# A transformer block on eight cores: the feed-forward network in pairs of chunks, with one bank for gates and one for ups

**Profiler page.** One profiled execution on the slowest core, in us unless ns is written; L12 is line 12 of the kernel. 1 busy time (PEld: TensorE's weight loads), 2 busy tenths in 40 slices (PEclk: granted clock), 3 DMA queues, 4 the chain that ended last, 5 costly groups with the idle time before them and its releaser, 6 DMA issues.

```text
span 140.2 us, 3405 instructions; the slowest of 8 cores (137.0 to 140.2 us)
## 1 busy us (share of the span) xinstructions
PE 128.6 (92%) x1182; PEld 102.7 (73%) x1182; DVE 101.6 (73%) x281; ACT 80.8 (58%) x196; POOL 56.4 (40%) x73
## 2 busy tenths in 40 slices
PE   6995599999789999999998999999999999995992
PEld 5794499887678976946875777798677787775791
DVE  6237877779999989896869898579978915424432
ACT  7475837786422277747238777467567466773400
POOL 5274207979099054730046395242210000005930
PEclk9999779999999999999999999999999999999999
DMA  5899123700353292043686034500000000491111
GB/s 66 205 266 313 77 65 78 180 19 5 112 157 73 73 224 52 2 117 90 143 213 131 0 115 108 124 2 2 0 5 0 2 10 2 110 230 41 37 37 37
DMA packets 6961, 12.34 MB, mean 88 GB/s; under 512 B 747, under 2 KB 5153, under 8 KB 6177
## 3 DMA queue, kind: packets, MB, share of 16 engines
q1 hardware_dynamic: 6736, 12.05, 33.8%
q10 hardware_dynamic: 209, 0.09, 0.3%
HBM read 9.91 MB, written 2.15 MB: 86 GB/s over the span
## 4 chain that ended last, share of the span: by engine, by line
PE 62%; DVE 14%; DMA 12%; issue 5%; SPq 3%; ACT 3%; DVEq 0%; ACTq 0%
PE gu_bank L462 14%; PE y_bank L621 11%; PE pv_bank L567 9%; PE v_bank L541 9%; PE a_bank L531 8%; DMA out<-result 6%; DMA xin<-x 6%; DVE neg_max L876 5%; PE v_bank L462 3%; DVE act L890 2%; PE a_bank L520 2%; DVE hidden_u L898 2%; PE v_bank L594 1%; PE y_bank L471 1%; ACT tanh L756 1%
## 5 line engine op out<-in xcount | busy, mean ns | idle before, releaser
L735 ACT ACTIVATE probs<-a_bank 128x512 f32<-128x512 f32 x64 | 36.8, 598 | 21.3 <-PE a_bank L531 19.9
L876 DVE TENSOR_REDUCE neg_max<-v_bank 128x2 f32<-128x512 f32 x64 | 42.9, 684 | 4.7 <-PE v_bank L541 4.4
L977 POOL TENSOR_TENSOR hidden<-hidden_u,gates_b 128x256 f32<-128x256 f32 x40 | 28.2, 733 | 37.2 <-DMA gates_b<-gates_dram 25.5
L541 PE MATMUL v_bank<-rows 123*128 123x256 bf16 x128 | 24.8, 275 | 2.3 <-DVE neg_max L876 1.3
L462 PE MATMUL gu_bank<-xnT_high,weights_high 128*128 128x256 f32 x80 | 26.0, 325 | 0.2 <-DVE hidden_u L898 0.2
L756 ACT ACTIVATE tanh<-gu_bank 128x256 f32<-128x256 f32 x40 | 15.3, 384 | 17.1 <-PE gu_bank L462 16.2
L621 PE MATMUL y_bank<-const,hidden 128*128 128x128 f32 x160 | 23.5, 276 | 1.4 <-DVE partial L906 1.4
L531 PE MATMUL a_bank<-rows 125*128 125x256 bf16 x128 | 23.5, 274 | 0.3 <-ACT probs L735 0.2
L462 PE MATMUL gu_bank<-xnT_low,weights_high 128*128 128x256 f32 x80 | 22.9, 287 | 0.0
L462 PE MATMUL gu_bank<-xnT_high,weights_low 128*128 128x256 f32 x80 | 22.7, 284 | 0.0
L621 PEld LDWEIGHTS y_bank<-const,hidden 128*128 128x128 f32 x160 | 20.5, 191 | 2.6 <-DVE partial L906 1.9
(11 more groups left out here) (86 smaller groups left out, 164.7 us busy)
## 6 DMA issues: line engine op xcount, KB each, us to landing
gates_b<-gates_dram SPq DMA_DIRECT2D x6, 576.0 KB, 7.7
const<-consts SPq DMA_DIRECT2D x6, 256.0 KB, 8.6
parts_dram<-parts SPq DMA_DIRECT2D x4, 384.0 KB, 2.8
rows<-parts_dram SPq DMA_DIRECT2D x8, 192.0 KB
rows<-parts_dram SPq DMA_DIRECT2D x4, 256.0 KB
const<-consts SPq DMA_DIRECT2D x1, 704.0 KB, 9.4
rows<-parts_dram SPq DMA_DIRECT2D x4, 128.0 KB
out<-result SPq DMA_DIRECT2D x4, 128.0 KB, 1.7
```

The source lines that it names most:

```text
L541: last = mm(dst[:, t * S:(t + 1) * S], qrows[b % DEPTH][0:SCAN_ROWS, s, t * P:(t + 1) * P], krows[b % DEPTH][0:SCAN_ROWS, s, :], start=Tru ...
L735: act_fn(probs[:, s % PB, :, :], src[:, :].rearrange("p (t s) -> p t s", t=T), ACT.Exp, scale=SCALE).then_inc(a_free, 1)
L876: v.tensor_reduce(neg_max[:, half, :, at], src[:, :].rearrange("p (t k) -> p t k", t=T), AX_X, ALU.max, negate=True).then_inc(v_free, 1)
L977: g.tensor_tensor(hidden[:, ch, :], hidden_u[:, n % HU, :], gates_b[b % DEPTH][:, min(ch, PAIRS), :], ALU.mult).then_inc(hidden_done, 1)
```

**Timings so far.**

| | before |
|---|---|
| time, median of 3 (lowest to highest) | 142.1 us (141.83 to 144.12) |
| profiled execution, its time | 141.95 us |
| its span on the slowest core | 140.2 us |
| TensorE products, busy | 128.6 us (92%) |
| TensorE weight loads, busy | 102.7 us (73%) |
| VectorE, busy | 101.6 us (73%) |
| ScalarE, busy | 80.8 us (58%) |
| GpSimd, busy | 56.4 us (40%) |

**Reference program.**

```python
xn = _layernorm(x, axis=-1)
x = x + attention(xn, wq, wk, wv, wo) + ffn(xn, ...)

# attention: 16 heads of 8, rotary embedding on q and k
scores = jnp.einsum('bqhd,bkhd->bhqk', xq, xk) / np.sqrt(hd)
probs = jax.nn.softmax(scores, axis=-1)
out = jnp.einsum('bhqk,bkhd->bqhd', probs, xv)
out = out.reshape(B, S, nh * hd) @ wo.T

# ffn: 16 experts of 64 hidden units, the best 2 for each token; one shared expert of 256
g = jnp.einsum('td,ehd->teh', xt, We_gate)
u = jnp.einsum('td,ehd->teh', xt, We_up)
y_all = jnp.einsum('teh,edh->ted', jax.nn.silu(g) * u, We_down)
y = the two chosen experts' outputs, weighted by their renormalized gates
shared = (jax.nn.silu(xt @ Ws_gate.T) * (xt @ Ws_up.T)) @ Ws_down.T
y = y + jax.nn.sigmoid(xt @ Wsg.T) * shared
```

**Modification.** The network works on pairs of chunks ("duos"), 20 in place of 40 chunks. The gate values of a duo (512 columns) fill one bank, `gate_bank`, and its up values another, `up_bank`; the two banks of before each held gate and up of one chunk. tanh, `act`, `hidden_u` and the gating product on GpSimd work on 512 columns each. `gate` and `up` are separate steps of TensorE, each with its own wait. `hidden_u` has 5 buffers of a duo (before 12 of a chunk), and `hidden` lies in the storage of the network's unsplit weights. The row maxima of a half of the heads are turned by one transpose (16 rows of 128) in place of two (8 rows of 256). The two products with `wo` of a sequence share one bank and one addition. All tables of times are new, and with them the order of steps on every engine.

```diff
+DUO = 2
+DUOS = CHUNKS // DUO
+NCH = B * DUOS
-NORM_AT = (-116.94, -57.96, -26.44, -16.76)
...
+NORM_AT = (-130.42, -66.0, -33.52, -9.4)
+PREP_AT = (-63.58, -34.61, -1.9, 20.53)
+GATE_AT = (-56.15, -19.46, 4.38, 53.27)
...
@@ steps_of_pe
-        for t in range(T):
-            add(TAIL_AT[b] + TAIL_OFF[2 + t], "wo", b, t)
+        add(TAIL_AT[b] + TAIL_OFF[2], "wo", b)
...
     for n in range(NCH):
+        add(GATE_FILL_AT[n], "gate", n)
         add(UP_AT[n], "up", n)
         add(DOWN_AT[n], "down", n)
@@ buffers
-        neg_max = sb("neg_max", [P, HALVES, T, HALF_HEADS])
-        shift = sb("shift", [HALF_HEADS, HALVES, SHIFT_ROWS, S], BF16)
-        PB, HU = 8, 12
+        neg_max = sb("neg_max", [P, HALVES, HALF_HEADS, T])
+        shift = sb("shift", [HALF_HEADS * T, HALVES, SHIFT_ROWS, P], BF16)
+        PB, HU = 8, 5
...
-        tanh = sb("tanh", [P, 2, S])
-        act = sb("act", [P, 2, S])
-        hidden_u = sb("hidden_u", [P, HU, S])
-        hidden = sb("hidden", [P, CHUNKS, S])
+        tanh = sb("tanh", [P, 2, DUO * S])
+        act = sb("act", [P, 2, DUO * S])
+        hidden_u = sb("hidden_u", [P, HU, DUO * S])
+        hidden = c("wgu").rearrange("p (n s) -> p n s", n=DUOS)
...
-        gu_bank = [bank(f"gu_bank{i}") for i in range(2)]
+        gate_bank, up_bank = bank("gate_bank"), bank("up_bank")
@@ send_shift
-            eng.dma_start(qrows[b % DEPTH][SCAN_ROWS + r:SCAN_ROWS + r + 1, half * HALF_HEADS:(half + 1) * HALF_HEADS, :],
-                          shift[:, half, r, :]).then_inc(shift_loaded[b][half], 16)
+            to = qrows[b % DEPTH][SCAN_ROWS + r:SCAN_ROWS + r + 1, half * HALF_HEADS:(half + 1) * HALF_HEADS, :]
+            eng.dma_start(to.rearrange("r h (t c) -> r (h t) c", t=T), shift[:, half, r, :])\
+                .then_inc(shift_loaded[b][half], 16)
@@ tensor
-                    for t in range(T):
-                        last = nc.tensor.transpose(dst[0:HALF_HEADS, t * P:(t + 1) * P], neg_max[:, half, t, :], ident)
-                    last.then_inc(v_filled, 1)
+                    nc.tensor.transpose(dst[0:HALF_HEADS * T, 0:P], neg_max[:, half, :, :].rearrange("p h t -> p (h t)"),
+                                        ident).then_inc(v_filled, 1)
...
-                elif name == "up":
+                elif name in ("gate", "up"):
                     (n,) = index
...
-                    if n > 1:
-                        pe.wait_ge(hidden_u_done, n - 1)
-                    for g in range(2):
-                        last = project(gu_bank[n % 2][:, g * S:(g + 1) * S], [w[:, ch, g, :] for w in wgu],
+                    if name == "gate":
...
+                        if n > 0:
+                            pe.wait_ge(act_done, n)
+                        dst, g, filled = gate_bank, 0, gate_filled
+                    else:
+                        if n > 0:
+                            pe.wait_ge(hidden_u_done, n)
+                        dst, g, filled = up_bank, 1, up_filled
+                    for c_ in range(DUO):
+                        last = project(dst[:, c_ * S:(c_ + 1) * S], [w[:, DUO * duo + c_, g, :] for w in wgu],
                                        [part[:, b, :] for part in xnT])
-                    last.then_inc(gu_filled, 1)
+                    last.then_inc(filled, 1)
@@ scalar
-                    act_fn(tanh[:, n % 2, :], gu_bank[n % 2][:, 0:S], ACT.Tanh, scale=0.5).then_inc(tanh_done, 1)
+                    act_fn(tanh[:, n % 2, :], gate_bank[:, :], ACT.Tanh, scale=0.5).then_inc(tanh_done, 1)
@@ vector
-                                           in1=gu_bank[n % 2][:, 0:S], op0=ALU.add, op1=ALU.mult)\
+                                           in1=gate_bank[:, :], op0=ALU.add, op1=ALU.mult)\
...
-                    v.tensor_tensor(hidden_u[:, n % HU, :], act[:, n % 2, :], gu_bank[n % 2][:, S:2 * S],
+                    v.tensor_tensor(hidden_u[:, n % HU, :], act[:, n % 2, :], up_bank[:, :],
                                     ALU.mult).then_inc(hidden_u_done, 1)
@@ gpsimd
-                    g.tensor_tensor(hidden[:, ch, :], hidden_u[:, n % HU, :], gates_b[b % DEPTH][:, min(ch, PAIRS), :],
-                                    ALU.mult).then_inc(hidden_done, 1)
...
+                    g.tensor_tensor(hidden[:, duo, :].rearrange("p (c s) -> p c s", c=DUO),
+                                    hidden_u[:, n % HU, :].rearrange("p (c s) -> p c s", c=DUO), by, ALU.mult)\
+                        .then_inc(hidden_done, 1)
```

More of the change, by code:

```diff
@@ new lines @@
+DUOS = CHUNKS // DUO
[3 more added lines that the diff above has]
+GATE_AT = (-56.15, -19.46, 4.38, 53.27)
+SCAN_AT = (-10.11, 11.94, 33.41, 53.87)
+MAIN_AT = (13.41, 33.1, 54.18, 76.98)
+TAIL_AT = (13.33, 42.76, 72.85, 126.64)
+SCAN_STEP = (1.15, 1.05, 0.79, 1.2)
+MAIN_STEP = (0.81, 0.76, 1.13, 2.11)
+GATE_FILL_AT = (-51.48, -36.23, -19.84, -15.79, -12.53, -8.22, -2.62, 1.24, 11.66, 18.1, 24.21, 33.96, 42.76,
+                45.89, 55.64, 60.72, 73.93, 82.23, 85.62, 100.79)
@@ new lines @@
+UP_AT = (-48.15, -27.11, -18.96, -14.75, -11.21, -5.44, 4.29, 14.51, 21.42, 28.58, 36.92, 40.44, 46.85, 56.71,
+         63.96, 79.23, 82.34, 91.16, 99.5, 112.89)
+TANH_LAG = 0.77
+DOWN_AT = (-13.14, -1.54, 6.45, 7.92, 12.95, 31.87, 35.86, 53.1, 53.44, 57.98, 62.83, 68.11, 85.43, 93.6,
+           97.7, 110.26, 135.91, 147.03, 162.14, 175.73)
+ACT_LAG = 1.99
+HIDDEN_LAG = 2.43
+GATED_LEAD = 14.89
+PARTIAL_LAG = 0.77
+ROUND_AT = (-91.32, -60.92, -42.3, -57.72, -27.95)
+SPLIT_AT = (-116.62, -58.86, -42.04, -31.59, -24.64)
@@ new lines @@
+PAD_AT = (-95.46, -147.63, -81.89, -18.04, -150.3, 24.4)
+WARM_AT = (-124.74, -84.98, -64.32, -122.21, -15.97, -94.62, -67.84, -80.13)
+NORM_OFF = (-31.82, -16.48, -0.61, 5.62, 12.52, -0.51)
+GATING_OFF = (-11.7, -0.13, 0.72, 0.53, 4.2, 5.55, 7.25, 9.86, 13.01)
+PREP_OFF = (-3.97, -3.72, -5.91)
+PARTS_OFF = (3.16, 11.69, 13.47, 16.77, 14.86)
+STORE_OFF = (-2.42, 7.4)
+GATES_OFF = (12.43, 28.01, 27.51, 39.83, 32.74, 40.97)
+MAX_OFF = (3.74, 3.71, 4.83, -11.55)
+SEND_GATES = 18.34
+PV_OFF = (2.78, 3.28)
@@ L135, in steps_of_pe @@
+TAIL_OFF = (18.99, 48.98, 64.97, 52.67)
 def steps_of_pe():
@@ L200, in steps_of_act @@
     steps = [(at + 0.3, step) for step, at in A_FILLS.items()]
-    steps += [(UP_AT[n] + 0.35, ("tanh", n)) for n in range(NCH)]
+    steps += [(GATE_FILL_AT[n] + TANH_LAG, ("tanh", n)) for n in range(NCH)]
     steps += [(ROUND_AT[i], ("round", i)) for i in range(WGU_PIECES)]
@@ L223, in steps_of_dve @@
     for n in range(NCH):
-        steps.append((UP_AT[n] + ACT_LAG, ("act", n)))
+        steps.append((GATE_FILL_AT[n] + ACT_LAG, ("act", n)))
         steps.append((UP_AT[n] + HIDDEN_LAG, ("hidden_u", n)))
@@ L232, in steps_of_dve @@
             steps += [(PREP_AT[b] + PARTS_OFF[i], ("parts", b, i)) for i in (0, 2, 4)]
-        last = DOWN_AT[CHUNKS * (b + 1) - 1]
+        last = DOWN_AT[DUOS * (b + 1) - 1]
         steps.append((last + PARTIAL_LAG, ("partial", b)))
@@ L256, in steps_of_sp @@
             steps.append((GATE_AT[b] + GATES_OFF[0], ("load_gates", b)))
-        steps.append((TAIL_AT[b] + TAIL_OFF[4], ("store_out", b)))
+        steps.append((TAIL_AT[b] + TAIL_OFF[3], ("store_out", b)))
         for half in range(HALVES):
@@ L395, in build @@
         pv_done, heads_t_done, den_done = sem("pv_done"), sem("heads_t_done"), sem("den_done")
-        gu_filled, tanh_done, act_done = sem("gu_filled"), sem("tanh_done"), sem("act_done")
+        gate_filled, up_filled, tanh_done, act_done = sem("gate_filled"), sem("up_filled"), sem("tanh_done"), sem("act_done")
         hidden_u_done, hidden_done, down_done = sem("hidden_u_done"), sem("hidden_done"), sem("down_done")
@@ L589, in _ @@
                 elif name == "wo":
-                    b, t = index
+                    (b,) = index
                     pe.wait_ge(a_free, A_INDEX["outT", b] + 1)
@@ L593, in _ @@
                         pe.wait_ge(wout_loaded, 16)
-                    mm(v_fill("wo", b, t)[:, 0:D], out_t[:, t * P:(t + 1) * P], wo,
-                       start=True, stop=True).then_inc(v_filled, 1)
-                elif name == "up":
-                    (n,) = index
[L599 to L603, removed]
-                    if n > 1:
-                        pe.wait_ge(hidden_u_done, n - 1)
-                    for g in range(2):
-                        last = project(gu_bank[n % 2][:, g * S:(g + 1) * S], [w[:, ch, g, :] for w in wgu],
+                    dst = v_fill("wo", b)
@@ new lines, in _ @@
+                    for t in range(T):
+                        last = mm(dst[:, t * D:(t + 1) * D], out_t[:, t * P:(t + 1) * P], wo, start=True, stop=True)
+                    last.then_inc(v_filled, 1)
+                elif name in ("gate", "up"):
+                    (n,) = index
+                    b, duo = divmod(n, DUOS)
+                    if name == "gate":
+                        if duo == 0:
+                            pe.wait_ge(xnT_done, b + 1)
+                        if b == 0:
```

(65 more changed lines are left out.)

13 lines of the change are left out of this document (1 added, 12 removed).

**Effect.** The edit saved 0.56% of the run time.

| | before | after |
|---|---|---|
| time, median of 20 runs each on one chip | 142.86 us | 141.61 us |
| ratio after to before, 95% interval | | 0.9944 (0.9919 to 0.9970) |
| VectorE, busy | 101.6 us | 101.3 us |
| ScalarE, busy | 80.8 us | 77.0 us |
| GpSimd, busy | 56.4 us | 53.6 us |

By the ratio the kernel became faster by 0.56%, some 0.8 us, clear of the noise and less than half of the forecast 2.1 us. The profiled execution of after took 142.55 us, 0.9 us above the median, with one core at 140.8 us and the next at 139.9, so its span is not to be set against the 140.2 us of before. What follows reads stages and operations, and takes the size of every effect from ratios.

What follows compares the result with a forecast made beforehand. The prediction took TensorE to bound most of the run, with VectorE tighter only in 20 to 40 us. It summed 142.1 - 1.0 - 1.1 + 0.5 = 140.5, put at 140.0 us for fewer hand-overs, range 137.0 to 143.5 us.

Steps and rivals of the forecast that it cites:

- TensorE bounds most of the run, and eight fewer transposes give it 1.0 us: TensorE holds 62% of the chain of waits; eight of its sixteen transposes of row maxima go, worth about 1.0 us.
- act and hidden_u cost VectorE 5.6 us less, and its 14% of the chain makes 1.1 us of that: VectorE's act and hidden_u fall from 33.0 to 27.4 us, 5.5% of its work; on its 19.6 us of chain, 1.1 us.
- VectorE is the tighter engine from 20 to 40 us, and its saving counts by its share of the chain: Only in 20 to 40 us is VectorE tighter, 17.26 us busy; its 5.5% saving applies to its 19.6 us of chain.
- The longer hand-over: The first pair passes tanh, act and hidden_u in longer operations, about 0.5 us later on a path VectorE holds.
- Fewer hand-overs take away some of TensorE's short idle pieces, 0.5 us: With the new order, fewer hand-overs cost TensorE some short idle pieces, taking the forecast from 140.5 to 140.0 us.
- The wait of 3.8 us for the store of the result keeps its cause: The 3.8 us wait near the end stays, since the stores stand in the same place of SyncE's order.
- The rival: single banks cost 0.25 us at each of 20 gate fills: Gate fills wait for the last act's bank read: 5 us, time 145 us; chance of slower by over 2%, 0.15.

**Why the prediction was right in its direction and wrong in its size.**

The change made the kernel faster by 0.56% (0.30% to 0.81%), 0.8 us, and the forecast was 142.1 to 140.0 us, 1.5%. **The main cause of the gain is the single product that turns the row maxima.** The kernel before with this alone came to 0.9941 of its time; the changed kernel with this undone came to 0.9989. Pairs of chunks and the new order together are worth nothing that can be measured. This is a balance of two larger terms, neither of which the prediction had, as far as the spans of single cores show: on cores at full clock they made the kernel 2.6 to 3.2 us longer (140.3 us without the turning, 137.1 and 137.7 us before), and they kept TensorE's clock up, where nearly all cores of the kernel before lost some of it between 15 and 20 us.

- *TensorE bounds most of the run, and eight fewer transposes give it 1.0 us.* This held. Alone the turning gave 0.59%, 0.8 us; with it undone the changed kernel lost 0.45% (0.9944 to 0.9989), 0.6 us. On cores of the same granted clock it is 0.85 us (139.35 to 138.5 us, clock 0.985 to 0.989) in the kernel before and 1.1 us (140.3 to 139.2 us, full clock) in the changed kernel. The forecast had priced TensorE alone, so the agreement may be in part luck: the same step made VectorE's subtraction (410 to 276 ns) and ScalarE's copy (356 to 250 ns) shorter too, and these runs don't part the three.
- *act and hidden_u cost VectorE 5.6 us less, and its 14% of the chain makes 1.1 us of that.* This is the step that failed: the saving did not reach VectorE's busy time, and a share of the chain did not turn what was saved into time. The price of the operations was right: at 0.68 us for each they would have fallen by 5.6 us, and they fell by 4.6 us, from 32.8 to 28.2 us, because one `act` took 1.70 us behind operations that waited. But VectorE's busy time went from 101.6 to 101.3 us only. Operations of 2 to 64 columns in the gating chains of the first two sequences, at 20 to 37 us, and above all of the second, took up to 2.70 us each and ended together with an operation of GpSimd: a scaling of 2 columns (`pair_w`) rose from 183 to 800 ns on average. These waits came with the new order, not with the wide operations: the order of after put on the kernel before raised its VectorE to 107.0 us, and the time by 1.9%. With a GpSimd memset moved out of that stretch and GpSimd's gating products there cut to a few columns (which leaves out most of the gating of one sequence), VectorE was busy 97.2 us and the kernel took 0.9808 of before, against 0.9944.
- *VectorE is the tighter engine from 20 to 40 us, and its saving counts by its share of the chain.* Over these 20 us TensorE was the busier one (18.80 us beside 17.26); VectorE was from 30 to 50 us (9.71 and 9.89 of 10 us). And multiplying 5.5% by VectorE's share of the chain was wrong even where the saving arrived. The pairs of chunks in the old order left VectorE at 97.2 us, 4.4 us below before, and the time was 1.5% above before; against the turning alone the pairs cost 2.1%. It is not the clock: among cores at 0.985 to 0.989 the pairs took 141.65 us against 138.5 of the turning alone, 3.15 us more. VectorE and TensorE run in order. Six products fill the bank before tanh can start, as before, but tanh then takes about 600 ns in place of 384 and `act` about 680 in place of 412. VectorE stood 9.1 us waiting for tanh (5.8 us before), and TensorE's score products waited 3.0 us for VectorE's maxima (1.3 us before). The longer hand-over was put at 0.5 us, once; in an order that was not made for it, the pairs cost about 3 us. That this is the hand-over, and not the joined `wo` step or the single banks, is argued from the waits and not shown.
- *Fewer hand-overs take away some of TensorE's short idle pieces, 0.5 us.* This failed too. Between 20 and 50 us TensorE ran 232 products in place of 260. The gap at 120 to 130 us that closed on the slowest core (TensorE busy 10.00 of 10 us in place of 8.57) paid part of it back.
- *The wait of 3.8 us for the store of the result keeps its cause.* This was a miss. The prediction looked at SyncE's order alone, which indeed stayed. But the wait depends on when VectorE comes to the next result as well, and that moved behind the landing. The wait is gone, on all cores.
- *TensorE's clock.* The sum had no term for it. In the kernel before, TensorE stood 3.17 us waiting for a normalized value and then had a granted clock of 0.66 from 15 to 20 us, the lower level of 1.2 GHz for a part of it; in the changed kernel it was at 1.00 there. Among the cores of the kernel before, those at 0.985 to 0.989 over the span took 1.7 to 1.9 us more than those at full clock, and those at 0.973 to 0.977 took 3.6 to 4.2 us more. By these spans, this term is why the pairs and the new order came out even and not slower; no run tried it by itself.
- *The rival: single banks cost 0.25 us at each of 20 gate fills.* In the changed kernel TensorE's products waited for `act` at 3 gate fills, 1.1 us in all, and for `hidden_u` at one up fill, 0.7 us. These waits are 1.8 us, not 5, and not all of them need have reached the end.

On why a small operation waits: the Trainium skill's page "SBUF — State Buffer", section "SBUF: two separate sides", says that VectorE and GpSimd share one pair of ports, which a VectorE operation needs in a two-port mode or, against a GpSimd operation that reads SBUF, with two inputs there; it is an exclusive lock for a whole instruction, the one that starts first gets it, and "the other fully blocks". The traces agree in the time of release (27.23 us beside 27.21, 33.05 beside 33.02) and in that `pair_w` took 0.17 us once GpSimd's operation was out of the way. They do not show that the first gets it: `pair_w` is recorded from 30.35 us on, while an earlier GpSimd operation ran, and 0.87 us before the memset with whose end it ended.

What stays open: what the kept clock is worth by itself, since no run kept the clock up in the old order and the figures above compare cores of the same runs; which part of the pairs' 2.1% in the old order is hand-over; and which part of the turning's 0.8 us is TensorE's, VectorE's and ScalarE's.

**What to carry to other kernels.**

When a change brings a new structure and a new order at once, time both crosses: here each alone cost about 2%, together they came out even, and a small third part was the whole gain. Read the row of the granted clock in both profiles, and compare cores of the same clock: the changed kernel without the turning stood at 0.9989 of before, and behind this lay some 3 us lost at full clock and a lower clock avoided. Wide operations save fixed cost (512 columns in 0.68 us, twice 256 in 0.82) but lengthen every hand-over between engines that run in order; count that for each place where the consumer has nothing else to do, before the saving is put on the chain. Before shortening the busy time of VectorE, look in its timeline for operations of a few columns that take a microsecond. Here they waited for GpSimd, and taking GpSimd's work out of their way was worth 1.0% to 1.4%, more than the whole change. No run had an order that does this with all the work kept; moving one memset brought the next operation in its place.

**What was not expected of the hardware.**

- A VectorE operation on 2 columns took 2.70 us where GpSimd ran two operations back to back (parts to 31.28 us, memset to 33.02 us); it and the two behind it ended within 0.05 us of the memset's end. The 64 row maxima, read from PSUM, stayed at 684 ns on average in both kernels.
- Such waits can outweigh what VectorE's real work saves. Between the two kernels `act` and `hidden_u` fell by 4.6 us, the shift by 1.1, the results and the recorded row maxima by 0.5 each, 6.7 us in all, and VectorE's busy time as a whole by 0.3. So the other groups, nearly all of them small gating operations, added 6.4 us.
- Core by core, the granted clock orders the kernel before: 137.1 us at full clock, 139.0 at 0.985 to 0.989 and 141.3 at 0.973 to 0.977, all in executions of one kernel on one chip. Behind a stand of TensorE of 3.17 us its products of 256 columns were recorded with 0.41 us in place of 0.28.
- An issue of the shift's DMA took ScalarE's queue a median of 627 ns from 8 rows of 256 and 518 ns from 16 rows of 128, though the bytes are the same.
